# Feed-forward layers: the first layer by Strassen's scheme over halves of 1024 tokens

### What does this kernel compute?

```python
# mixture of experts: h is the normed x; E=4, Hd=2048, d=512
gw = softmax(h @ w_moe_gate.T)                              # (2048, 4)
hid = silu(einsum('btd,efd->btef', h, w1) + b1)             # first layer
eo = einsum('btef,edf->bted', hid, w2) + b2                 # second layer
x = x + einsum('bte,bted->btd', gw, eo)
...
# feed-forward: 16 blocks of 128 hidden units, the best 4 of each token count
mask = top 4 of softmax(xf @ w_router + b_router)
h = relu(einsum('nd,ebd->neb', xf, w1b) + b1b)
y = einsum('neb,ebd,ne->nd', h, w2b, mask) + b2
```

### Which lines change?

The first layer of 1024 tokens (two groups, A1 and A2) and a pair of two columns of 128 hidden units is cut in halves along tokens, width and hidden units, and made of seven products of the halves' sums: operands A11, S1, A12, S2, S4, S3, A22 of the tokens and B11, B21, B22, T1 to T4 of the weights. A product is 2 chunks x 3 matmuls of 512 columns. Three of the banks are resumed after ScalarE has copied their contents out, and VectorE adds two banks' contents for three of the four results. A step is now a subset with a half of the tokens (1024): two pairs in the first layer, then eight tiles in the second. The experts run for the first half through all 16 subsets, then for the second half, then the last layer's 4 subsets for each half: 40 steps. The weights are therefore read and split twice. The operands of the first half are made before the first step, and those of each next phase at the end of the step that closes the one before it. The second layer uses 3 banks in turn and not 4, the first layer 4, the transposes one. All steps are unrolled where loops were.

The core of the diff:

```diff
-                def up(f):
-
-                    cols = slice(f * P, (f + 1) * P)
-                    bank = up_bank(f, mixed)
-                    for c in range(DC):
-                        at = bass.ds(DC * g + c, 1)
-                        mm = three_products(pe, bank[:], up_hi[par][:, c, cols], up_lo[par][:, c, cols],
-                                            h_hi[:, at, :].rearrange("p o n -> p (o n)"), h_lo[:, at, :].rearrange("p o n -> p (o n)"),
-                                            c == 0, c == DC - 1 and e is not None)
-                    if e is None:
-                        if mixed and f == 0:
-                            pe.wait_ge(s["leftT_done"], g + 1)
-                        mm = pe.matmul(bank[:], shut[:, bass.ds(BLOCKS * g + FC * j + f, 1)].to_broadcast([P, P]),
-                                       left_outT[:], start=False, stop=True)
-                    mm.then_inc(s["up_done"], 1)
-
...
+        A11, S1, A12, S2, S4, S3, A22 = range(7)
+        B11, B21, B22, T1, T2, T3, T4 = range(7)
+        RAW12 = 3
...
+        sums = fr.sbuf("sums", [P, 2, GROUP])[:]
+        weight_sums = sums.rearrange("p c n -> p (c n)").rearrange("p (o c f) -> p o c f", o=4, c=2)
+        stages = fr.sbuf("stage", [P, 4, GROUP])
+        stage = [stages[:, i, :] for i in range(4)]
...
+        plan = [(p, True, p, sub) for p in range(2) for sub in range(MOE_SUBS)]
+        plan += [(2 + h, False, h, MOE_SUBS + j) for h in range(2) for j in range(FFN_SUBS)]
...
+            def product(q, bank, o, w, first, last):
+                for c in range(2):
+                    mm = three_products(pe, bank[:], up_hi[q % 2][:, w, c, :], up_lo[q % 2][:, w, c, :],
+                                        keep["r_hi"][:, 2 * o + c, :], keep["r_lo"][:, 2 * o + c, :],
+                                        first and c == 0, last and c == 1, not first)
+                return mm
...
+                def up_begin(q):
+                    i = q % 2
+                    pe.wait_ge(s["up_split"], q + 1)
+                    operand(n, i, A11)
+                    if q >= 2:
+                        pe.wait_ge(s["hid_hi_done"], hidden_count(q - 2, 1, 0))
+                    product(q, chain_bank(q), A11, B11, True, True).then_inc(s["product_done"], 1)
+                    operand(n, i, S1)
+                    if q:
+                        pe.wait_ge(s["added"], add_count(q - 1, 12))
+                    product(q, ps_5, S1, T1, True, True).then_inc(s["product_done"], 1)
+                def up_middle(q):
+                    i = q % 2
+                    operand(n, i, A12)
+                    if q:
+                        pe.wait_ge(s["added"], add_count(q - 1, 11 if moe else 22))
+                    mm = product(q, ps_2, A12, B21, True, moe)
+                    if not moe:
+                        if not i and opens[n]:
+                            pe.wait_ge(s["shut_done"], 1)
+                            pe.wait_ge(s["leftT_done"], 2 * half + 2)
+                        mm = mask(ps_2, half, 0, sub, 2 * i, False)
+                    mm.then_inc(s["product_done"], 1)
+                    operand(n, i, S2)
+                    pe.wait_ge(s["copied"], copy_count(q, 1))
+                    product(q, chain_bank(q), S2, T2, False, True).then_inc(s["product_done"], 1)
+                def up_end(q):
+                    i = q % 2
+                    operand(n, i, S4)
+                    pe.wait_ge(s["copied"], copy_count(q, 5))
+                    mm = product(q, ps_5, S4, B22, False, moe)
+                    if not moe:
+                        mm = mask(ps_5, half, 0, sub, 2 * i + 1, False)
+                    mm.then_inc(s["product_done"], 1)
+                    operand(n, i, S3)
+                    pe.wait_ge(s["copied"], copy_count(q, 6))
+                    product(q, chain_bank(q), S3, T3, False, True).then_inc(s["product_done"], 1)
+                    if not moe:
+                        pe.wait_ge(s["added"], add_count(q, 11))
+                        mask(ps_2, half, 1, sub, 2 * i + 1, True).then_inc(s["m22"], 1)
+                def up_fourth(q):
+                    i = q % 2
+                    operand(n, i, A22)
+                    pe.wait_ge(s["added"], add_count(q, 22))
+                    mm = product(q, chain_bank(q), A22, T4, False, moe)
+                    if not moe:
+                        mm = mask(chain_bank(q), half, 1, sub, 2 * i, False)
+                    mm.then_inc(s["product_done"], 1)
+                def down(u, fs):
+                    t = HALF_TILES * n + u
+                    g, toks = u // TILES_PER_GROUP, slice(u % TILES_PER_GROUP * P, (u % TILES_PER_GROUP + 1) * P)
+                    if fs[0] == 0 and t >= 3:
+                        pe.wait_ge(s["acc_done"], t - 2)
+                    for f in fs:
+                        q = q0 + f // 2
+                        pe.wait_ge(s["down_split"], q + 1)
+                        pe.wait_ge(s["hid_done"], hidden_count(q, g, f % 2))
+                        mm = three_products(pe, ps_down[t % 3][:], hid_hi[:, g, f, toks], hid_lo[:, g, f, toks],
+                                            down_hi[q % 3][:, f % 2, :], down_lo[q % 3][:, f % 2, :], f == 0, f == FC - 1)
+                    if fs[-1] == FC - 1:
+                        mm.then_inc(s["down_done"], 1)
+                up_begin(q0)
+                up_middle(q0)
+                up_end(q0)
+                slot(0)
+                up_begin(q1)
+                slot(1)
+                up_middle(q1)
+                slot(2)
+                up_fourth(q0)
+                up_end(q1)
+                slot(3)
+                down(0, (0, 1))
+                down(1, (0, 1))
+                slot(4)
+                up_fourth(q1)
+                down(0, (2, 3))
+                slot(5)
+                down(1, (2, 3))
+                down(2, (0, 1, 2, 3))
+                slot(6)
+                down(3, (0, 1, 2, 3))
+                slot(7)
+                for u in range(TILES_PER_GROUP, HALF_TILES):
+                    down(u, (0, 1, 2, 3))
...
+            def up_plain_hi(q):
+                if q <= last_pair:
+                    if q >= 2:
+                        act.wait_ge(up_in[q % 2], 16 * (q // 2))
+                        act.wait_ge(s["product_done"], product_count(q - 2, 4))
+                    act.activation(up_hi[q % 2][:, 0:3], up_raw[q % 2][:, 0:3], copy).then_inc(s["up_plain_hi"], 1)
+            def up_sum_hi(q):
+                if q <= last_pair:
+                    act.wait_ge(s["up_sums"], q + 1)
+                    act.activation(up_hi[q % 2][:, 3:7], weight_sums, copy).then_inc(s["up_sum_hi"], 1)
...
+            def operand_hi(p, o):
+                if p:
+                    act.wait_ge(s["product_done"], product_count(2 * first_of[p] - 1, {A11: 1, S1: 5, A12: 2, S2: 6, S4: 3, S3: 7, A22: 4}[o]))
+                if o in (S1, S2, S4, S3):
+                    act.wait_ge(s["op_sum"], 4 * p + (S1, S2, S4, S3).index(o) + 1)
+                else:
+                    act.wait_ge(s["h_raw_done"], HALF_TILES * p + (TILES_PER_GROUP if o != A22 and not p else HALF_TILES))
+                act.activation(keep["r_hi"][:, op_rows(o), :], raw_operand(o), copy).then_inc(s["op_hi"], 1)
...
+                def copy_first(q):
+                    act.wait_ge(s["product_done"], product_count(q, 1))
+                    if q:
+                        act.wait_ge(s["hid_done"], hidden_count(q - 1, 0, 0))
+                    act.activation(stage[0], chain_bank(q)[:], copy).then_inc(s["copied"], 1)
+                def copy_fifth(q):
+                    act.wait_ge(s["product_done"], product_count(q, 5))
+                    if q:
+                        act.wait_ge(s["hid_done"], hidden_count(q - 1, 1, 1))
+                    act.activation(stage[2], ps_5[:], copy).then_inc(s["copied"], 1)
...
+                def hidden(q, g, col, src, at):
+                    f = 2 * (q % 2) + col
+                    if n:
+                        act.wait_ge(s["down_done"], HALF_TILES * (n - 1) + TILES_PER_GROUP * (g + 1))
+                    bias = up_bias[:, FC * sub + f:FC * sub + f + 1]
+                    act.activation(hid_hi[:, g, f, :], src, func, bias=bias)
+                    act.activation(stage[at], src, func, bias=bias).then_inc(s["hid_hi_done"], 1)
+                def hidden11(q):
+                    act.wait_ge(s["added"], add_count(q, 11))
+                    hidden(q, 0, 0, stage[0], 0)
...
+                def hidden21(q):
+                    act.wait_ge(s["product_done"], product_count(q, 4))
+                    if q:
+                        act.wait_ge(s["hid_done"], hidden_count(q - 1, 1, 0))
+                    hidden(q, 1, 0, chain_bank(q)[:], 3)
+                copy_first(q0)
+                copy_fifth(q0)
+                down_weight_hi(q1)
+                copy_second(q0)
+                hidden11(q0)
```

(261 more changed lines are left out.)

583 lines of the change are left out of this document (230 added, 353 removed).

### Where does the old version spend its time?

One profiled execution on the slowest core, in us unless ns is written; L12 is line 12 of the kernel. 1 busy time (PEld: TensorE's weight loads), 2 busy tenths in 40 slices (PEclk: granted clock), 3 DMA queues, 4 the chain that ended last, 5 costly groups with the idle time before them and its releaser, 6 DMA issues.

```text
span 2657.2 us, 35910 instructions
## 1 busy us (share of the span) xinstructions
PE 2536.3 (95%) x13984; PEld 2058.0 (77%) x13984; DVE 1173.9 (44%) x1966; ACT 841.4 (32%) x1396; POOL 52.8 (2%) x30
## 2 busy tenths in 40 slices
PE   6999978998969999999999999999999999999999
PEld 3667667887857788888888888888888887777777
DVE  6545457878764433334333333333343334643322
ACT  3333243333336322222222222222222223432221
POOL 0000011011000000000000000000000000000000
PEclk9999989999978999999999999999999999999999
DMA  8556420000022100000000000000000000000001
GB/s 345 231 198 244 161 70 9 9 17 10 9 70 68 44 0 36 32 32 0 32 36 32 0 32 32 36 0 32 32 32 0 36 32 32 1 32 15 17 16 47
DMA packets 28160, 139.91 MB, mean 53 GB/s; under 512 B 4336, under 2 KB 4592, under 8 KB 18864
## 3 DMA queue, kind: packets, MB, share of 16 engines
q1 hardware_dynamic: 28080, 138.76, 13.8%
HBM read 130.36 MB, written 8.39 MB: 52 GB/s over the span
## 4 chain that ended last, share of the span: by engine, by line
PE 67%; DVE 1%; ACT 1%; issue 1%; SPq 0%; DMA 0%; DVEq 0%; ACTq 0%
PE ff_ps_up L83 11%; PE ff_ps_up L81 11%; PE ff_ps_up L82 11%; PE ff_ps_down L81 11%; PE ff_ps_down L82 11%; PE ff_ps_down L83 11%; PE ff_ps_up L1221 1%; PE ff_ps_up L1257 1%; PE ff_ps_up L1228 0%; DVE ff_stats L1463 0%; PE ff_ps_down L1228 0%; ACT ff_hid L1357 0%; DVE x_res L1590 0%; DMA ff_hid<-x_scratch 0%; DVE ff_hid L1485 0%
## 5 line engine op out<-in xcount | busy, mean ns | idle before, releaser
L1386 ACT ACTIVATE ff_hid<-ff_ps_up,ff_up_bias 128x512 f32<-128x512 f32 x320 | 220.2, 688 | 1192.6 <-PE ff_ps_up L83 959.2
L1549 DVE TENSOR_TENSOR ff_hid_lo<-ff_hid,ff_hid_hi 128x512 fp32r<-128x512 f32 x320 | 221.6, 693 | 765.2 <-ACT ff_hid_hi L1387 765.2
L81 PE MATMUL ff_ps_up<-r_hi,ff_up_hi 128*128 (+1 forms) x1280 | 516.2, 403 | 0.3 <-DVE ff_share L1498 0.3
L83 PE MATMUL ff_ps_up<-r_hi,ff_up_lo 128*128 (+1 forms) x1280 | 509.3, 398 | 0.0
L82 PE MATMUL ff_ps_up<-r_lo,ff_up_hi 128*128 (+1 forms) x1280 | 508.5, 397 | 0.0
L81 PE MATMUL ff_ps_down<-ff_down_hi,ff_hid_hi 128*128 128x512 f32 x1280 | 505.0, 395 | 0.0
L83 PE MATMUL ff_ps_down<-ff_down_hi,ff_hid_lo 128*128 128x512 f32 x1280 | 498.9, 390 | 0.0
L82 PE MATMUL ff_ps_down<-ff_down_lo,ff_hid_hi 128*128 128x512 f32 x1280 | 498.8, 390 | 0.0
L1602 DVE SCALAR_TENSOR_TENSOR x_res<-ff_ps_down,ff_share_by,x_res 128x512 f32 (+1 forms) x256 | 181.1, 751 | 259.7 <-PE ff_ps_down L83 258.0
L83 PEld LDWEIGHTS ff_ps_up<-r_hi,ff_up_lo 128*128 128x128 f32 x1280 | 242.6, 190 | 58.5
L82 PEld LDWEIGHTS ff_ps_up<-r_lo,ff_up_hi 128*128 128x128 f32 x1280 | 242.8, 190 | 56.7
(11 more groups left out here) (230 smaller groups left out, 2849.8 us busy)
## 6 DMA issues: line engine op xcount, KB each, us to landing
xa_ctxT<-ctxT SPq DMA_DIRECT2D x16, 2056.0 KB, 7.8
passing<-up_w SPq DMA_DIRECT2D x20, 1024.0 KB, 4.8
passing<-down_w SPq DMA_DIRECT2D x20, 1024.0 KB, 6.9
passing<-ctxN SPq DMA_DIRECT2D x8, 2048.0 KB
xa_ctxN<-ctxN SPq DMA_DIRECT2D x8, 2048.0 KB
passing<-attn_w SPq DMA_DIRECT2D x6, 1024.0 KB, 5.1
x_res<-x SPq DMA_DIRECT2D x4, 1024.0 KB, 12.3
x_scratch<-la_xn SPq DMA_DIRECT2D x8, 512.0 KB, 2.8
```

The lines of the kernel that those rows point to most:

```text
L81: pe.matmul(out, w_hi, m_hi, start=first, stop=False)
L83: return pe.matmul(out, w_lo, m_hi, start=False, stop=last)
L1386: act.activation(hid[:, f % 2 if mixed else f, :], bank[:], func, bias=bias)
L1549: dve.tensor_tensor(hid_lo[:, f, :], hid[:, f % 2 if mixed else f, :], hid_hi[:, f, :].bitcast(F32), ALU.subtract).then_inc(s["hid_done"], 1)
```

### What were the times without the change?

| | before |
|---|---|
| median time | 2655.35 us |
| profiled execution, its own time | 2658.98 us |
| its span | 2657.2 us |
| TensorE (PE) busy | 2536.3 us, 95% |
| VectorE (DVE) busy | 1173.9 us, 44% |
| ScalarE (ACT) busy | 841.4 us, 32% |
| mean granted TensorE clock | 0.98 |
| DMA moved | 139.91 MB |
| longest waits of TensorE in the feed-forwards | 17.8 us in 9 waits of a transpose for the normed tile |

### Did it help?

Run time went down by 4.0%.

The kernel takes 2548.36 us (median of 4 runs, 2547.36 to 2552.03) where the one before takes 2655.39 us beside it: a ratio of 0.9598, 95% interval 0.9582 to 0.9614, faster by 107 us. The profiled execution took 2548.61 us, its span is 2546.8 us.

What follows compares the result with a forecast made beforehand. TensorE, busy throughout the feed-forwards, was taken to set the time: 2655 - 110 + 15 + 22 + 12 + 8 - 5 = 2597 us, 8 times in 10 between 2566 and 2634 us; faster 0.93.

Steps and rivals of the forecast that it cites:

- 480 matmuls: First layer: seven of eight products cut 3840 matmuls to 3360, so 480 x 0.23 = 110 us leave the path.
- the 52 us of side costs: Whole kernel: costs set against the 110 us gain, 15 + 22 + 12 + 8 - 5 us.
- gaps that go away: First group of the kernel before: its gaps give back about 5 us.
- The steps: Inside each step: tight order, a 1.4 us product handing its bank to a copy; 0.4 us a step, 15 us.
- the last product of the second pair of hidden columns: First layer of a step: the tightest handover of a bank to a copy, with no slack to speak of.
- the allowance: Each step: 0.4 us for tight order on top of 41.4 us for 180 matmuls, 15 us in all.
- The start: Before the first product: eight tiles instead of four, seven operands, second pair's weights; 22 us more, 5 us given back.
- The changes of half: Three later changes of half: they meet a full VectorE and cost 4 us each, 12 us.
- Statistics and softmax: Statistics and the softmax with its search for the best blocks: they cost 8 us.
- VectorE's load: Each step: splitting weights twice and adding products takes 25 us of VectorE in 41 us, which fits.

### Why was the prediction right in direction and wrong in size?

**The main cause, and it was priced rightly.** The forecast took 480 matmuls off the first layer at 0.23 us each, 110 us. With one of the seven products made twice, which puts these 480 matmuls back and changes nothing else, the kernel took 2657.07 us, as much as the kernel before (ratio 1.001, 1.0000 to 1.0019), and 109 us more than the changed kernel's 2548.36 us. So the whole gain of 107 us is the eighth of the first layer's matmuls that is left out, on an engine that is busy all the time; the rest of the change adds up to nothing, within 5 us. The price had to be taken from the distance of two starts and not from the listed duration of 0.39 us, by which the same 480 would have been 187 us.

**What failed: the 52 us of side costs that were set against it.** The forecast was 15 us for tight places inside the steps, 22 us for the longer start, 12 us for the three changes of half and 8 us for statistics and softmax, less 5 us for gaps that go away. By the two traces the feed-forwards' time beyond their clean steps was 88.7 us before and 85.6 us after, so these terms came to -3 us where 37 us were forecast, and clean steps (those without a tile to transpose) to -104 us where -95 us were forecast.

- *The steps (forecast +15 us).* The forecast held that the last product of the second pair of hidden columns had no slack, since its bank must first be copied out. The timeline of one clean step after:

```profile
1352.42 0.57 ACT L1493 ACTIVATE ff_stage<-ff_ps_up 128x512 f32<-128x512 f32 x1
...
1354.45 0.40 PE L83 MATMUL ff_ps_up<-r_hi,ff_up_hi 128*128 128x512 f32 x1
```

  The copy that frees the bank ends at 1352.99 us and the product starts at 1354.45 us, 1.5 us of slack, and TensorE starts a matmul every 0.233 us throughout these products. The same copy of the first pair is tighter, and not tight either: it ends at 1344.05 us for a product that starts at 1344.65 us, 0.6 us later, without a wait.

```profile
1343.45 0.60 ACT L1493 ACTIVATE ff_stage<-ff_ps_up 128x512 f32<-128x512 f32 x1 [1.26 <-PE ff_ps_up L85]
...
1344.65 0.40 PE L83 MATMUL ff_ps_up<-r_hi,ff_up_hi 128*128 128x512 f32 x1
```

  A step of the experts takes 41.6 us where 41.4 us stood in the forecast without the allowance, 0.2 x 40 = 8 us, and that is no wait but the spacing of matmuls. A third of the second layer's weights now lie in the tiles `r_hi` and `r_lo`, beside the token operands of the first layer. From 1220 to 1500 us its matmuls start 0.233 us apart on average, like those of the first layer, and the others of the second layer 0.228 us apart. Clean steps with none of them take 41.31 to 41.45 us, those with 48 of them 41.65 to 41.79 us. No wait of TensorE is listed in either.
- *The start (forecast +22 - 5 us).* Measured +4.6 us (60.1 for 55.5 us). The wait came, 10.6 us ahead of the fourth product, with a granted clock of 0.56 from 820 to 830 us. But the start before was little better: its tiles were woven into the first subset, and there TensorE stood still for 19.4 of 168 us at a mean clock of 0.88. After, it stood still for 24.5 of 92 us at 0.74, and then for none of the next 344 us. First before, then after:

```profile
778.00:946.00 168.00, 148.56 (x681) 123.26 (x682) 78.09 (x151) 81.81 (x154) 0.52 (x1) 0.88 0.18 56
```

```profile
778.00:870.00 92.00, 67.48 (x289) 56.73 (x290) 60.43 (x98) 47.58 (x79) 0.98 (x2) 0.74 0.22 73
870.00:1214.00 344.00, 344.00 (x1539) 280.77 (x1538) 210.80 (x321) 163.55 (x256) 0.00 (x0) 1.00 0.18 57
```

  The forecast priced the new start in full and the old one with 5 us. With ScalarE's first two copies of banks moved ahead of the second pair's weights the wait only split in two (3.3 and 4.1 us), and the kernel took 2549.11 us: it hangs on the chain of operands and on these weights both, so moving one piece of work gives nothing.
- *The changes of half (forecast +12 us).* Measured: nothing. At the first change three steps took 126.5 us, of which clean ones and one tile make 126.2 us, and from 1200 to 2540 us, with all three changes, TensorE waited 0.7 us in all. This is the overlap's doing and not luck: with the operands' sums and remainders moved behind the last eviction, the kernel took 2581.35 us, 10 us more for each change. The forecast took VectorE to be full there. It has gaps of 2 us between the last evictions of an ordinary step, and most of the chain fits into them. An ordinary step, then the one that closes the first half:

```profile
1457.14 0.75 DVE L1760 SCALAR_TENSOR_TENSOR x_res<-ff_ps_down,ff_share,x_res 128x512 f32<-128x512 f32 x1 [2.02 <-PE ff_ps_down L85]
1459.91 0.75 DVE L1760 SCALAR_TENSOR_TENSOR x_res<-ff_ps_down,ff_share,x_res 128x512 f32<-128x512 f32 x1 [2.02 <-PE ff_ps_down L85]
```

```profile
1499.46 0.74 DVE L1760 SCALAR_TENSOR_TENSOR x_res<-ff_ps_down,ff_share,x_res 128x512 f32<-128x512 f32 x1
1500.13 1.22 DVE L1684 TENSOR_TENSOR r_lo<-ff_h_raw,r_hi 128x1024 fp32r<-128x1024 f32 x1
1501.26 1.22 DVE L1684 TENSOR_TENSOR r_lo<-ff_sums,r_hi 128x1024 fp32r<-128x1024 f32 x1
1502.39 0.74 DVE L1760 SCALAR_TENSOR_TENSOR x_res<-ff_ps_down,ff_share,x_res 128x512 f32<-128x512 f32 x1
```

- *Statistics and softmax (forecast +8 us).* Everything after the start took 25.5 us beyond clean steps and 33.2 us before, 7.7 us less and not 20 us more with the changes. A part of this: before, TensorE waited 3.2 us for the first tile of the last layer and had a clock of 0.81 and 0.85 over 10 us each, and now it does not wait there.

```profile
2226.00:2236.00 10.00, 6.82 (x28) 5.31 (x26) 7.34 (x15) 3.71 (x6) 0.00 (x0) 0.81 0.00 0
2236.00:2246.00 10.00, 10.00 (x51) 8.49 (x50) 4.86 (x10) 6.23 (x11) 0.00 (x0) 0.85 0.00 0
```

**VectorE's load.** The forecast of 25 us of VectorE in a step of 41 us was near: 315.75 us in 500 us are 26 us in 41.6 us. It is free in the ordinary steps only. With remainders of weights made twice, 3.0 us more in each step, most steps kept their length to 0.01 us, but the kernel took 2570.77 us, 22 us more: 13 us around the changes of half, 3 us at the start, 2.6 us in three single steps, and 2 us ahead of the feed-forwards, which are not the edit's.

The failing step in general: each new cost was estimated alone and added, with no look at whether it fell into slack and what the old kernel paid in the same place.

### What carries over to other kernels?

On an engine with no gaps, work left out is worth its count times the distance of two starts, and that sum comes first. Work added to engines with a third of their time used cost nothing here until it met a stretch where they are full; look for those stretches (start, changes of phase) one by one and subtract what the old kernel lost there. A chain that prepares the next phase belongs beside the last work of the current one: here its place was worth 31 to 33 us.

### What did the runs show of the hardware?

Matmuls of 512 columns with a weight load each start 0.2273 us apart in the second layer of the kernel before and 0.233 us in the first layer of both kernels (means of the distances of two starts, 950 to 2200 us), at a granted clock of 1.00 and with no wait listed. The difference goes with the tile that the operand of 512 columns lies in. In the kernel after the second layer has 0.228 us where that operand is in a buffer of its own and 0.233 us where it is in `r_hi` or `r_lo`, with the same operand on the other side (1220 to 1500 us, 430 and 164 distances). What it is about that tile was not tried. After a wait they start 0.43 us apart (the first ones of the feed-forwards at 811.12 and 811.55 us, with a granted clock of 0.50 from 802 to 812 us), at the lower of the two clock levels, 1.2 GHz. The Trainium skill, "TensorE: Matmul & The Clock Gate", section "Wait — 56ns, not 53.3ns?", gives 426.7 ns cold and 215.7 ns warm for 512 columns: the cold figure agrees with this trace, the warm one is 12 to 18 ns under it, and the trace decides.

With the operands late, two waits of 6.0 us in all at the first change of half cost 10.3 us, since the granted clock was 0.75 over the 20 us around them and the matmuls behind each wait started 0.427 us apart.
